# A graph-attention kernel on one core: ScalarE's wait for V's last stores moved from its first comparison of the loop to the first head's end

## The chip, the cores and the metric

The kernel runs on one core of a Trainium2 chip. The metric is the device time of one execution in microseconds (us). The program is launched once and computes everything, from the inputs in HBM to the output in HBM. The engines that matter are PE (TensorE, the matrix engine; PEld is its weight load), ACT (ScalarE), DVE (VectorE), POOL (GpSimd) and SP, which issues nearly all transfers. Engines run side by side, each through its own list of instructions in order, and wait for each other by semaphores.

## The reference

There are 6144 nodes with 512 features, 8 heads of 64 features each, and a mask `adj` of 6144 x 6144.

```python
h = jnp.einsum('ni,hif->hnf', x, W)
s1 = jnp.einsum('hnf,hf->hn', h, a1)
s2 = jnp.einsum('hnf,hf->hn', h, a2)
scores = jax.nn.leaky_relu(s1[:, :, None] + s2[:, None, :], negative_slope=0.2)
scores = jnp.where(adj[None] > 0, scores, -9e15)
att = jax.nn.softmax(scores, axis=-1)
out = jnp.einsum('hnm,hmf->hnf', att, h)
out = jnp.transpose(out, (1, 0, 2)).reshape(N, NHEADS * OUT_FEATS)
x = _layernorm(x + jax.nn.elu(out), axis=-1)
```

## The kernel before, in words

The exponential of a leaky ReLU is one product of a row factor and a column factor where s1 + s2 is positive, and another product where it is negative. So no exponential is taken per pair of nodes. For each pair the kernel only needs the sign, as a mask, and two matrix products: one with the "positive" mask times one set of column-weighted features, one with the "negative" mask times another set. The weighted features are called V, in two parts (high and low halves in 16 bits) for each sign. The masks are bytes read as 8-bit floats.

**The prologue.** x is turned and multiplied by W, tile by tile (48 tiles of 128 nodes). For tile t, PE makes the features (line 1124), DVE and ACT scale and split them (lines 785, 795 and 798 on DVE, 585, 590 and 591 on ACT, function `h_tile`). The results of two tiles are gathered in one of three staging areas, in the buffers `z`, `adjt` and `shared`. SP stores each pair to `v_scratch` in HBM (line 422), and the semaphores `v_stored[0]` and `v_stored[1]` count those stores in turn. DVE's last step on a tile counts `lo_made`. Meanwhile `adj` is loaded in units, cast to bytes by DVE (line 722) and turned by a transposing DMA (line 374). Three of the six comparisons of head 0 (segments 0 to 2) are already made in the prologue, between tiles.

**The loop.** It has 48 "heads" n: 6 blocks of 1024 rows times 8 attention heads. Each has 6 segments s of 8 tiles. For each segment q = 6n + s:
- ACT and DVE compare the row scores with the column scores, 8 instructions in all, mostly 6 or 7 on ACT (line 540) and 1 or 2 on DVE (line 809).
- DVE's `take_positive` (line 823) makes the positive mask, `take_negative` (line 831) the negative one, 2.2 us each.
- PE does 128 matmuls (line 1148), 16 sums over 8 tiles, in six PSUM banks. The head's last segment goes bank by bank, so that the first half of the sums is ready before the second.

At a head's end ACT copies the low part of the sums out of PSUM into `raw`, which lies in `z`, in two halves (`low_parts`, line 615). DVE adds the high part to it (`join`, line 864). PE may start the next head once the first `join` has freed its first three banks. These are placed inside the next head: on ACT the first half comes after the comparisons of segment 1, on DVE the first `join` comes after `take_positive(n, 1)`.

What sets the order around the change is the program text itself, a list for each engine. On DVE the order at segment s is: `take_positive(n, s)`; the first `join` where s is 1; a cast (line 722) where s is odd; the comparisons of segment s + 1; the second `join` where s is 1; `take_negative(n, s)`. On ACT it is the comparisons of segment s, and `low_parts` where s is 1 and 2. A comparison of segment q waits until the mask buffer of segment q - 4 has been used (`pos_used`, `neg_done`), `take_negative` waits until PE is done with segment q - 2 (`seg_used`), and segment 0 of a head also waits for its row scores (`s1b_loaded`, loaded into `s1b` or the start of `z` by line 467). SP loads V for a head in three pieces (line 415): head 0's pieces come from `v_scratch` once the stores of them are in.

The wait that the change moves is at lines 643 to 645, just before ACT's loop: `lo_made` at its end value and both `v_stored` at theirs, that is, until every pair of V is in HBM. Its reason is that `raw` overlaps the staging area in `z`.

Of the kernel before, what the change touches and what calls it, by code (L numbers as in the profile page):

```python
# [41 lines left out]
def bass_gat(nc, x, adj, W, a1, a2, out):  # L42
    N, K = x.shape
    NH, _, D = W.shape
    NT = N // P
    KC = K // P
# [19 lines left out]
    with ctx:  # L66
# [3 lines left out]
        def sem(name):  # L70
            return ctx.enter_context(nc.semaphore(name))
# [157 lines left out]
        lo_made = sem("lo_made")  # L229
        v_stored = [sem("v_stored0"), sem("v_stored1")]  # L230
# [306 lines left out]
        def _(act):  # L537
# [67 lines left out]

            def low_parts(n, half):
                if half == 0:
                    act.wait_ge(half_summed, n + 1)
                    if n:
                        act.wait_ge(added, n)  # L610
                else:
                    act.wait_ge(seg_used, (n + 1) * NSEG)
                banks = ps[:, 3 * half:3 * half + 3, 0:PER_BANK * REG].rearrange("p b (r f) -> p b r f", f=REG)
                dst = raw[:, 9 * half:9 * half + 9].rearrange("p (b r) f -> p b r f", b=3)
                act.activation(dst, banks[:, :, :, D1:REG], ACT.Copy, scale=1.0 / LO  # L615
                               ).then_inc(low_b if half else low_a, 1)
# [23 lines left out]
                act.activation(lx[i % 2], lx[i % 2], ACT.Identity, bias=lshift[:, i % 2:i % 2 + 1],  # L640
                               scale=lscale[:, i % 2:i % 2 + 1]).then_inc(ln_normed, 1)

            act.wait_ge(lo_made, 2 * NT)
            for e in range(2):
                act.wait_ge(v_stored[e], NT // 4 * 16)
            for n in range(NHEADS):
                b, h = n // NH, n % NH
                for s in range(NSEG):
                    if n or s >= MADE:
                        q = n * NSEG + s  # L650
                        if s == 0:
                            act.wait_ge(s1b_loaded[n % 2], (n // 2 + 1) * 16)
                        if q >= 4:
                            act.wait_ge(pos_used, q - 3)
                            act.wait_ge(neg_done, q - 3)
                        for c in ACT_TILES[s]:
                            if s == 2 and n and c == 2:
                                low_parts(n - 1, 1)
                            if q in LN_NORM and c == 3:
                                normalise_rows(LN_NORM[q])  # L660
                            if s == NSEG - 1 and n and c == 3:
                                negative_part(n - 1)
                            i = compare(n, s, c)
                        i.then_inc(cmp_act, 1)
                    if s == 1 and n:
                        low_parts(n - 1, 0)
            low_parts(NHEADS - 1, 0)
            negative_part(NHEADS - 1, 0, HALVES[0])
            low_parts(NHEADS - 1, 1)
# [610 lines left out]
```

## Time and profile before

| | |
|---|---|
| median of 3 runs | 2411.84 us (2411.19 to 2413.12) |
| profiled execution, its own time | 2411.99 us |
| its span in the trace | 2410.2 us |
| PE busy | 2356.2 us, 98% of the span |
| DVE busy | 2225.2 us, 92% |
| ACT busy | 2209.5 us, 92% |
| POOL busy | 692.7 us, 29% |
| chain that ended last | PE line 1148 82%, ACT line 540 4% |

The chain is followed back from the last instruction to what released it, step by step. An engine's idle time is given with what ended it. All times in the rows are from the span's start.

### The profile page before, as it was taken

Reading aid. Unit: us, or ns where it says so; the run is one execution under the profiler, and the core shown is the slowest. Engines: PE = TensorE matmul, PEld = TensorE weight load, DVE = VectorE, ACT = ScalarE, POOL = GpSimd, SP = SyncE. Lnnn points to the kernel's source line nnn. Section 1 sums busy time; section 2 is a strip of 40 time slices with the busy share of each in tenths; the row PEclk is TensorE's granted clock in tenths of the full one; section 3 lists DMA queues with packets and bytes.
Section 4 is the critical chain, followed back from the end, with each engine's and each line's share of the span. In section 5 each row is a group of like instructions: output and inputs, shape, how many; then the busy total and the mean of one; then the engine's idle time right before and its main releaser. Section 6 shows DMA issues by size and latency. Waiting matters only on the chain.

```text
span 2410.2 us, 83632 instructions
## 1 busy us (share of the span) xinstructions
PE 2356.2 (98%) x37640; PEld 2214.3 (92%) x37640; DVE 2225.2 (92%) x2086; ACT 2209.5 (92%) x2600; POOL 692.7 (29%) x688
## 2 busy tenths in 40 slices
PE   7999989999999999999999999999999999999996
PEld 3444589999999999999999999999999999999996
DVE  6477899999999999999999999999999999999996
ACT  3287799999999999999999999999999999999995
POOL 0000000000024352442533524425335244453550
PEclk9999999999999999999999999999999999999998
DMA  9699996776977768978678977788888889424221
GB/s 280 181 253 290 277 259 177 218 205 191 316 208 214 233 193 246 322 204 246 199 221 249 278 242 219 207 234 269 269 219 205 238 218 268 173 77 156 86 82 41
DMA packets 460488, 521.86 MB, mean 217 GB/s; under 512 B 208976, under 2 KB 381008, under 8 KB 441680
## 3 DMA queue, kind: packets, MB, share of 16 engines
q1 hardware_dynamic: 455680, 514.92, 73.9%
q8 instruction: 296, 4.85, 0.8%
q10 hardware_dynamic: 4448, 1.57, 0.3%
q14 instruction: 64, 0.52, 0.1%
HBM read 398.20 MB, written 80.48 MB: 199 GB/s over the span
## 4 chain that ended last, share of the span: by engine, by line
PE 82%; ACT 5%; DMA 3%; DVE 2%; SPq 1%; issue 1%; ACTq 0%; DVEq 0%
PE ps L1148 82%; ACT shared L540 4%; DMA v_scratch<-shared 1%; DMA v_scratch<-adjt 1%; SPq L374 1%; DMA v_scratch<-z 1%; DMA adjt<-adj_f 0%; DVE shared L823 0%; DVE shared L798 0%; ACT adjt L585 0%; DVE adjt L798 0%; SPq L359 0%; ACT shared L585 0%; DVE z L798 0%; DVE shared L809 0%
## 5 line engine op out<-in xcount | busy, mean ns | idle before, releaser
L1148 PE MATMUL ps<-shared 128*128 128x130 f16 x36864 | 2100.9, 220 | 10.7 <-DVE z L864 4.4
L1148 PEld LDWEIGHTS ps<-shared 128*128 128x128 fp8e4 x36864 | 2099.7, 97 | 12.5 <-DVE shared L823 7.8
L540 ACT ACTIVATE shared<-z,n 128x1024 int8<-128x1024 f32 x912 | 959.9, 1138 | 0.0
L540 ACT ACTIVATE shared<-s1b,n 128x1024 int8<-128x1024 f32 x899 | 946.6, 1139 | 8.6 <-DMA v_scratch<-shared 8.6
L823 DVE TENSOR_TENSOR shared<-shared,adjt 128x2048 int32<-128x2048 int32 x288 | 659.4, 2290 | 69.7 <-ACT shared L540 66.3
L831 DVE TENSOR_TENSOR shared<-shared,adjt 128x2048 int32<-128x2048 int32 x288 | 657.7, 2284 | 3.5 <-PE ps L1148 3.3
L1234 POOL TENSOR_SCALAR lt<-lmv 128x1 f32<-128x1 f32 x40 | 108.7, 2719 | 1490.8 <-DVE lmv L912 1490.8
L722 DVE TENSOR_SCALAR adj_f<-adj_in 128x2048 uint8<-128x2048 int32 x144 | 175.8, 1221 | 20.5 <-DMA adjt<-adj_f 20.3
L809 DVE TENSOR_SCALAR shared<-s1b,sc 128x1024 int8<-128x1024 f32 x253 | 180.7, 750 | 0.0
L1124 PE MATMUL ps<-shared 128*128 128x512 f32 x384 | 169.0, 600 | 4.7 <-ACT z L585 2.3
L809 DVE TENSOR_SCALAR shared<-z,sc 128x1024 int8<-128x1024 f32 x240 | 171.5, 749 | 0.0
L1124 PEld LDWEIGHTS ps<-shared 128*128 128x128 f32 x384 | 72.7, 191 | 99.4 <-issue 86.7
L615 ACT ACTIVATE z<-ps 128x585 f32<-128x585 f32 x96 | 63.3, 659 | 68.2 <-PE ps L1148 68.2
L1242 POOL TENSOR_TENSOR lt<-lt 128x1 f32<-128x1 f32 x120 | 120.4, 1003 | 9.4
L1240 POOL TENSOR_TENSOR lt<-lscale 128x1 f32<-128x1 f32 x120 | 119.9, 999 | 9.6
L1246 POOL TENSOR_TENSOR lscale<-lscale,lt 128x1 f32<-128x1 f32 x120 | 116.6, 971 | 10.0
L1244 POOL TENSOR_SCALAR lt<-lt 128x1 f32<-128x1 f32 x120 | 101.9, 849 | 10.5
L864 DVE TENSOR_TENSOR z<-ps,z 128x585 f32<-128x585 f32 x96 | 72.9, 759 | 9.5 <-ACT z L615 8.9
L1237 POOL TENSOR_SCALAR lscale<-lt 128x1 int32<-128x1 int32 x40 | 58.7, 1466 | 3.2
L874 DVE TENSOR_TENSOR z<-z,ac 128x1040 f32<-128x1040 f32 (+1 forms) x49 | 59.4, 1213 | 0.1
L585 ACT ACTIVATE z<-ps,z 128x64 f32<-128x64 f32 x192 | 41.7, 326 | 10.8 <-DVE z L785 10.8
L1084 PE MATMUL ps<-shared,Wa 128*16 128x512 f32 x96 | 45.0, 613 | 2.6 <-DVE Wa L714 2.6
(108 smaller groups left out, 766.3 us busy)
## 6 DMA issues: line engine op xcount, KB each, us to landing
shared<-v_scratch SPq DMA_DIRECT2D x144, 1040.0 KB, 7.7
adj_in<-in_adj_dram SPq DMA_DIRECT2D x144, 1024.0 KB, 8.0
adjt_scratch<-z SPq DMA_DIRECT2D x120, 256.0 KB, 7.3
adjt<-adjt_scratch SPq DMA_DIRECT2D x30, 1024.0 KB, 8.0
v_scratch<-z SPq DMA_DIRECT2D x12, 1040.0 KB, 7.5
z<-in_x_dram SPq DMA_DIRECT2D x48, 256.0 KB, 4.8
s1b<-negs_scratch SPq DMA_DIRECT2D x24, 512.0 KB, 6.5
z<-negs_scratch SPq DMA_DIRECT2D x24, 512.0 KB, 6.5
```

The lines of the kernel that those rows point to most:

```text
L540: return act.activation(cmp_i8[(n * NSEG + s) % 4][:, c // 2, c % 2], s1b[n % 2], ACT.Sign, bias=n2[:, h, s * SEG + c:s * SEG + c + 1])
L722: dve.tensor_scalar(adj_f8[:, g % 2], adj_in[:, g % 2], 0.0, float(ONE_F8), ALU.is_gt, ALU.mult).then_inc(adj_cast, 1)
L809: i = dve.tensor_scalar(cmp_i8[q % 4][:, c // 2, c % 2], s1b[n % 2], sc[:, NH + h, s * SEG + c:s * SEG + c + 1], -1.0, ALU.is_lt, ALU.mult)
L823: dve.tensor_tensor(cmp32[q % 4], cmp32[q % 4], adjt32[:, s * SW:(s + 1) * SW], ALU.bitwise_and).then_inc(pos_done, 1)
L831: dve.tensor_tensor(neg32[s % 2], cmp32[q % 4], adjt32[:, s * SW:(s + 1) * SW], ALU.bitwise_xor).then_inc(neg_done, 1)
L1124: i = pe.matmul(ps[:, 2 + t % 4], xT[:, t, c], Wsb[:, c], start=(c == 0), stop=(c == KC - 1))
L1148: return pe.matmul(ps[:, r // PER_BANK, at:at + REG], m[:, c // 2, c % 2, t * P:(t + 1) * P], V[hp][:, s * SEG + c, sg], start=first, stop ...
L1234: pool.tensor_scalar(v, lmv[:, 1:2], EPS, None, ALU.add).then_inc(ln_step, 1)
L1240: pool.tensor_tensor(rr, r, r, ALU.mult).then_inc(ln_step, 1)
L1242: pool.tensor_tensor(rr, rr, half, ALU.mult).then_inc(ln_step, 1)
L1244: pool.tensor_scalar(rr, rr, 1.5, None, ALU.add).then_inc(ln_step, 1)
L1246: pool.tensor_tensor(r, r, rr, ALU.mult).then_inc(ln_step, 1)
```

## The change

ACT's three waits stood ahead of its loop over the heads. They now stand in `low_parts`, in the first call of it (head 0, first half), ahead of the copy that overwrites the staging area. No instruction of any engine is added, taken away or put in another place, apart from what carries the waits. After the change the lines below it are 4 and then 1 higher in number (`low_parts` copies at line 619).

```diff
@@ -605,6 +605,10 @@
             def low_parts(n, half):
                 if half == 0:
+                    if n == 0:
+                        act.wait_ge(lo_made, 2 * NT)
+                        for e in range(2):
+                            act.wait_ge(v_stored[e], NT // 4 * 16)
                     act.wait_ge(half_summed, n + 1)
                     if n:
                         act.wait_ge(added, n)
@@ -640,9 +644,6 @@
-            act.wait_ge(lo_made, 2 * NT)
-            for e in range(2):
-                act.wait_ge(v_stored[e], NT // 4 * 16)
             for n in range(NHEADS):
                 b, h = n // NH, n % NH
                 for s in range(NSEG):
```

ScalarE's list before the change, from the last tile's two copies (lines 590 and 591) to the comparisons of segment 4 (line 540 is a comparison; those that read `s1b` are head 0's, those that read `z` head 1's):

```order
L590 ACTIVATE shared<-shared 128x8x64 [waits h_free]
L591 ACTIVATE shared<-shared 128x8x64
L540 ACTIVATE shared<-s1b,n 128x1024 [waits v_stored1,v_stored0,lo_made]
L540 ACTIVATE shared<-s1b,n 128x1024 x5
L540 ACTIVATE shared<-s1b,n 128x1024 [waits neg_done,pos_used]
L540 ACTIVATE shared<-s1b,n 128x1024 x6
```

Here the first comparison of the loop carries the three waits. In the changed kernel the same place reads:

```order
L590 ACTIVATE shared<-shared 128x8x64 [waits h_free]
L591 ACTIVATE shared<-shared 128x8x64
L540 ACTIVATE shared<-s1b,n 128x1024 x6
L540 ACTIVATE shared<-s1b,n 128x1024 [waits neg_done,pos_used]
L540 ACTIVATE shared<-s1b,n 128x1024 x6
```

The six comparisons of segment 3 wait for nothing. Further down, ScalarE's list before the change at the end of head 0, where the comparisons of head 1's segments 0 and 1 stand ahead of the copy of `low_parts` (line 615):

```order
L540 ACTIVATE shared<-z,n 128x1024 [waits neg_done,pos_used,s1b_loaded1]
L540 ACTIVATE shared<-z,n 128x1024 x6
L540 ACTIVATE shared<-z,n 128x1024 [waits neg_done,pos_used]
L540 ACTIVATE shared<-z,n 128x1024 x5
L615 ACTIVATE z<-ps 128x585 [waits half_summed]
L540 ACTIVATE shared<-z,n 128x1024 [waits neg_done,pos_used]
L540 ACTIVATE shared<-z,n 128x1024
L615 ACTIVATE z<-ps 128x585 [waits seg_used]
```

The first copy waits for half of the head's sums and for nothing else. The same place in the changed kernel (the copy is line 619 there):

```order
L540 ACTIVATE shared<-z,n 128x1024 [waits neg_done,pos_used,s1b_loaded1]
L540 ACTIVATE shared<-z,n 128x1024 x6
L540 ACTIVATE shared<-z,n 128x1024 [waits neg_done,pos_used]
L540 ACTIVATE shared<-z,n 128x1024 x5
L619 ACTIVATE z<-ps 128x585 [waits v_stored1,half_summed,v_stored0,lo_made]
L540 ACTIVATE shared<-z,n 128x1024 [waits neg_done,pos_used]
L540 ACTIVATE shared<-z,n 128x1024
L619 ACTIVATE z<-ps 128x585 [waits seg_used]
```

The first copy out of PSUM now carries the moved waits beside its own for `half_summed`. Thirty-two comparisons stand ahead of it that stood behind them.

## Rows read from the trace of the kernel before

**Rows 1.** The page's first part: busy time of each engine, share, instructions.

```profile
PE 2356.2 (98%) x37640; PEld 2214.3 (92%) x37640; DVE 2225.2 (92%) x2086; ACT 2209.5 (92%) x2600; POOL 692.7 (29%) x688
```

**Rows 2.** Chain of waits: start us, duration us, what; 288 to 2258 us.

```profile
288.98 7.69 DMA v_scratch<-shared
...
332.40 0.77 DVE z L864
...
333.42 1034.34 PE ps L1148 x18170
...
1368.13 714.52 PE ps L1148 x12550
...
2126.62 131.31 PE ps L1148 x2304
```

**Rows 3.** Timeline of ACT, 296 to 331 us: start, duration, instruction [idle before <-releaser].

```profile
296.77 19.87 ACT L540 ACTIVATE shared<-s1b,n 128x1024 int8<-128x1024 f32 x19 [8.63 <-DMA v_scratch<-shared]
...
330.06 0.64 ACT L615 ACTIVATE z<-ps 128x585 f32<-128x585 f32 x1
```

**Rows 4.** Timeline of DVE, 303 to 333 us, same columns.

```profile
303.15 2.29 DVE L823 TENSOR_TENSOR shared<-shared,adjt 128x2048 int32<-128x2048 int32 x1 [5.14 <-ACT shared L540]
305.36 1.22 DVE L722 TENSOR_SCALAR adj_f<-adj_in 128x2048 uint8<-128x2048 int32 x1
...
310.43 2.29 DVE L823 TENSOR_TENSOR shared<-shared,adjt 128x2048 int32<-128x2048 int32 x1 [0.98 <-ACT shared L540]
...
316.67 2.29 DVE L823 TENSOR_TENSOR shared<-shared,adjt 128x2048 int32<-128x2048 int32 x1 [0.42 <-ACT shared L540]
318.88 1.22 DVE L722 TENSOR_SCALAR adj_f<-adj_in 128x2048 uint8<-128x2048 int32 x1
...
320.68 2.28 DVE L831 TENSOR_TENSOR shared<-shared,adjt 128x2048 int32<-128x2048 int32 x1
323.95 2.29 DVE L823 TENSOR_TENSOR shared<-shared,adjt 128x2048 int32<-128x2048 int32 x1 [0.99 <-ACT shared L540]
...
330.19 2.29 DVE L823 TENSOR_TENSOR shared<-shared,adjt 128x2048 int32<-128x2048 int32 x1 [0.42 <-ACT shared L540]
```

**Rows 5.** Timeline of PE, 287 to 400 us, same columns.

```profile
287.01 15.26 PE L1148 MATMUL ps<-shared 128*128 128x130 f16 x264 [1.11 <-ACT shared L585]
305.50 15.97 PE L1148 MATMUL ps<-shared 128*128 128x130 f16 x256 [3.23 <-DVE shared L823]
323.11 7.50 PE L1148 MATMUL ps<-shared 128*128 128x130 f16 x128 [1.64 <-DVE shared L831]
333.42 66.75 PE L1148 MATMUL ps<-shared 128*128 128x130 f16 x1170 [2.81 <-DVE z L864]
```

**Rows 6.** Timeline of SP's issues, 290 to 299 us, same columns.

```profile
290.01 6.66 SPq L374 DMA_TRANSPOSE adjt<-adj_f  x1
296.77 1.00 SPq L415 DMA_DIRECT2D shared<-v_scratch  x2
297.81 0.43 SPq L467 DMA_DIRECT2D z<-negs_scratch  x1
298.29 0.43 SPq L359 DMA_DIRECT2D adj_in<-in_adj_dram  x1
298.76 9.46 SPq L374 DMA_TRANSPOSE z<-adj_f  x1
```

**Rows 7.** DMA view, issues near 290.0, 296.8, 297.8, 298.3, 298.8: us to landing.

```profile
adjt<-adj_f SPq DMA_TRANSPOSE x1, 10.5
...
shared<-v_scratch SPq DMA_DIRECT2D x1, 1040.0 KB, 7.5
...
z<-negs_scratch SPq DMA_DIRECT2D x1, 512.0 KB, 10.2
...
adj_in<-in_adj_dram SPq DMA_DIRECT2D x1, 1024.0 KB, 12.7
...
z<-adj_f SPq DMA_TRANSPOSE x1, 13.1
```

**Rows 8.** Windows: A:B, length, busy by engine, PEclk, DMA share, GB/s.

```profile
302.30:305.50 3.20, 0.00 (x0) 0.00 (x1) 2.35 (x2) 3.20 (x4) 0.00 (x0) 0.89 0.99 415
305.50:321.50 16.00, 15.97 (x256) 15.79 (x256) 14.59 (x11) 16.00 (x16) 0.00 (x0) 0.92 1.14 322
330.60:333.40 2.80, 0.01 (x1) 0.01 (x1) 2.80 (x3) 2.80 (x5) 0.00 (x0) 1.00 0.66 169
```

## The prediction, made before the changed kernel ran

> **What bounds the kernel now.** I read the page's busy shares first: PE is busy 98% of the span, DVE and ACT 92% each [rows 1]. Averages of that kind do not say what the start of the loop is worth, so the chain of waits came next. From 333.42 us on, the chain is one unbroken run of matmuls, 1034.34 us and then 714.52 us of them, and it is on PE again from 2126.62 us [rows 2]. So whatever makes the matmuls of head 1 start earlier than 333.42 should move the whole rest by as much, and what happens ahead of that point counts only through that start. Ahead of it the chain goes back through DVE's first join at 332.40 to the last store of V, which lands at 288.98 + 7.69 = 296.67 [rows 2].
>
> Then the timelines of the three engines. The reader is to see in ACT's that it stands idle for 8.63 us until 296.77, released by that store [rows 3], that is from 288.14 on. DVE's next piece of work that needs ACT, take_positive of segment 3, starts at 303.15 after 5.14 us of idling for ACT, and four more of ACT's results come 0.98, 0.42, 0.99 and 0.42 us late for DVE [rows 4]. PE pauses three times: 3.23 us ahead of segment 3, 1.64 us ahead of segment 5, 2.81 us ahead of head 1 [rows 5]. So in this stretch ACT is behind DVE, and DVE behind PE.
>
> **What goes.** The wait itself, 8.63 us of ACT. Everything ACT does up to its first copy out of PSUM could come 8.63 us earlier. Nothing else in its list stops it: segment 3 has no wait of its own left, and for segments 4 and 5 the masks four segments back belong to segments 0 and 1. PE's run of 264 matmuls from 287.01 is the last 8 of segment 0 and all of segments 1 and 2 [rows 5], so PE is through segment 1 by about 287.01 + 136 x 57.8 ns = 294.9, while ACT comes to segment 5 about 13 comparisons of 19.87 / 19 = 1.05 us after 288.14, at 301.7.
>
> **What is late next.** I walked DVE's list from 298.01 (303.15 less the 5.14), since DVE is the engine that releases head 1. Its own work between there and the first join stays what it is; only its idle pieces can go. They sum to 5.14 + 0.98 + 0.42 + 0.99 + 0.42 = 7.95 us [rows 4]. That is less than ACT's 8.63, so the gain can't be the whole wait. New waits that could take their place, one by one:
> - The cast that stood at 305.36 would come at 305.36 - 5.14 = 300.22. It needs the byte buffer that the transposing transfer issued at 290.01 [rows 6] still reads, and this lands 10.5 us later [rows 7], at 300.51. With some 0.1 us for the release, the cast waits 0.4 us. This is the one new wait that I price on the path.
> - take_positive of segment 4: ACT would be ready at 310.43 - 8.63 = 301.80, DVE arrives at 310.43 - 5.14 - 0.98 + 0.4 = 304.71. No wait, 2.9 us to spare.
> - take_positive of segment 5: ACT 308.04, DVE 310.53. 2.5 us to spare. It also needs the transposes through the one issued at 290.01, landed by 300.51.
> - The cast at 318.88: DVE arrives at 318.88 - 6.54 + 0.4 = 312.74. Its load was issued at 298.29 and takes 12.7 us, to 310.99; the transpose it waits for was issued at 298.76 and takes 13.1, to 311.86 [rows 6, 7]. 0.9 us to spare.
> - ACT's first comparison of head 1 needs its row scores, issued at 297.81 and landing 10.2 us later, at 308.01 [rows 6, 7]. ACT arrives at 296.77 + 19.87 - 8.63 = 308.01 at the latest, so it may lose 0.1 to 0.2 us there. I carry 0.15 on ACT's side.
> - take_positive of head 1's segment 0: ACT 323.95 - 8.63 + 0.15 = 315.47, DVE 323.95 - 7.53 + 0.4 = 316.82. 1.3 us to spare.
> - take_positive of head 1's segment 1: ACT 330.19 - 8.63 + 0.15 = 321.71, DVE 330.19 - 7.95 + 0.4 = 322.64. 0.9 us to spare.
> - PE's own work: segment 3 can start when PE ends segment 2, at 287.01 + 15.26 = 302.27, since the mask is made by 298.01 + 2.29 = 300.3. Three segments are 384 matmuls; at the later pace of 66.75 us / 1170 = 57.05 ns they take 21.9 us, at the pace of 7.50 / 128 = 58.6 ns they take 22.5 [rows 5]. PE ends head 0 at 324.2 to 324.8. The piece of V for segments 4 and 5 was issued at 296.77 and takes 7.5 us [rows 6, 7], to 304.3, before segment 4 starts near 309.7.
> - take_negative of segment 5 comes at 320.68 - 6.54 + 0.4 = 314.54 [rows 4] and needs segment 3 out of PE, by 309.7. It ends 2.28 us later, at 316.8, and PE reaches segment 5 between 302.27 + 256 x 57.05 ns = 316.9 and 317.3. That is just in time; a tenth of a wait here would only move PE's end of head 0, which has a microsecond to spare.
>
> **The moved waits where they are now.** They sit on ACT's copy that stood at 330.06 [rows 3] and comes near 321.5. The store that they wait for landed at 296.67 and nothing of the change touches it: SP issues it as before. So the waits are met 25 us before ACT asks. Behind them stand head 1's comparisons and DVE's join, none of which feels it. The copy's real condition is half of segment 5 on PE: about 317.0 + 72 x 57 ns = 321.1, at the slower pace 321.5, so it may be held by a few tenths. DVE reaches the join only at 322.64 + 2.2 = 324.85, when this copy, 0.64 us long, has been over for 2 us.
>
> **The sum.** The join comes at 332.40 - 7.95 + 0.4 = 324.85, and head 1 starts on PE 1.02 us later, as before (333.42 - 332.40): at 325.87, after PE's own end of 324.8. The gain is 7.95 - 0.4 = 7.55 us. The second join needs ACT's second copy, behind PE's last matmul of the head at 324.8, so by 325.5, and DVE comes there near 328.0. Head 1 therefore meets the same backlog that it had. After that PE has no pause to give back until 1367.76, so the gain carries: 2411.99 - 7.55 = 2404.44 for an execution like the profiled one. That one is 0.15 above the median of the runs shown, so I predict a median of 2404.3.
>
> The bounds of the unknown costs: if the cast does not wait at all, 7.95, and 2403.9. The transposes' own landings here run from 10.5 to 13.1 us after issue [rows 7]; if the one issued at 290.01 took the longer time, the cast would wait 3.0 instead of 0.4 and the gain would be 4.95, or 2406.9.
>
> **A point about the matrix clock.** Between 302.3 and 305.5 PE did nothing, and its granted clock was 0.89 on average over that stretch and 0.92 over the next 16 us [rows 8]: it fell from its 2.4 GHz level to the 1.2 GHz one towards the end of the pause and stayed there a while. The 256 matmuls took 15.97 us there against 256 x 57.05 ns = 14.60, so 1.37 us went to it. The 2.8 us pause ahead of head 1 left the clock at 1.00 [rows 8]. In the sum the longest pause of PE becomes 325.87 - 324.5 = 1.4 us, so no fall is counted. The Trainium skill ("TensorE: Matmul & The Clock Gate", section "HAM oscillation — how this bites in real kernels") holds that pauses between groups of matmuls drop the clock and that the next group then starts at the lower one. By that rule alone the shortened pause could still meet a drop at head 1's start, where it is on the path; the pause of 2.8 us there does not agree with it, the one of 3.2 us does.
>
> **The rivals.**
> - *A transfer takes ACT's place.* The transfers landing around 300 and 312 us hold DVE's casts for longer than 0.4 us. For it: the casts now follow them by under 1 us, and the DMA engines are full in this stretch, a share of 0.99 and 1.14 [rows 8]. Against it: their issues all stand ahead of anything the change moves. Price as above, 2.6 us more: 2406.9.
> - *The gain is given back.* ACT and DVE, at 92% busy [rows 1], fall behind PE later, or something with a clock of its own (transfers of adj, row normalisation on POOL) sets the pace, or ACT was in truth not ready at 288.14. Then the time stays at 2411.8. Against it: the runs of 1034 and 714 us on PE without a stop [rows 2].
> - *Slower: the clock.* The pause ahead of head 1 meets a fall of the clock and the backlog on PE's side lasts. From the row above, 16.00 x 0.16 = 2.6 us at the lower level cost 1.37 us, so 0.53 us for each. One such fall costs 1.4 and leaves a gain of 6.2, or 2405.7. To be slower by 0.2% (4.8 us), 7.55 + 4.8 = 12.4 us must be lost, that is 23 us at the lower level, half of head 1. It decides the sign only from 14 us on. The time would be 2416.6. PE runs without a pause there, which speaks against it.
>
> **How the numbers follow.** My forecast, a gain of 6.2 to 7.95, has a chance of 0.78; a transfer in ACT's place 0.10; the gain given back in most part 0.09; slower 0.03. For 8 in 10 I take the forecast with its noise (the runs before spread from -0.65 to +1.28 around their median) and most of the transfer rival: 2403.2 to 2407.0. What a measurement here can tell from no change is 0.2%, or 4.8 us, so faster means below 2407.0. Of the transfer rival about two thirds is below that. Faster 0.86, within 0.2% 0.11, slower 0.03.
>
> **What would show it.** In the changed kernel's profile ACT's idle time of 8.63 us before its first loop comparison is gone, and that comparison starts near 288.1. DVE's take_positive of segment 3 starts near 298.0 with no idle time put down to ACT. The cast after it waits 0.2 to 0.6 us for a transfer. PE has no pause of 3 us at 302, its clock stays at 1.00 there, and head 1 starts at 325.5 to 326.3 behind a pause of 1 to 2 us. The copy that carries the waits is held by PE if by anything, not by a store. I am wrong if head 1 starts later than 328, if PE's long run after it is broken, or if ACT's first comparison waits for something new.

## The result, and the profile after

| | before | after |
|---|---|---|
| median | 2411.19 us (2409.84 to 2413.12, 5 runs) | 2401.99 us (2399.28 to 2403.30, 5 runs) |
| ratio, 95% interval | | 0.9961, 0.9949 to 0.9974 |
| profiled execution | 2411.99 us, span 2410.2 us | 2402.52 us, span 2400.7 us |
| head 1's first matmul | 333.42 us | 323.20 us |

The change made the kernel faster by 9.2 us by this comparison; its interval is 6.3 to 12.3 us. The forecast was 2404.3 with a range of 2403.2 to 2407.0. The direction and the mechanism held. The measured median lies 1.2 us below the range: the gain was sized 0.5 us too small, and the range allowed too little for the spread between executions.

The timeline of ACT after the change (start, duration, instruction, [idle before <-releaser]) answers to [rows 3]:

```profile
285.34 0.61 ACT L591 ACTIVATE shared<-shared 128x512 f16<-128x512 f32 x1
285.86 19.86 ACT L540 ACTIVATE shared<-s1b,n 128x1024 int8<-128x1024 f32 x19
305.83 13.63 ACT L540 ACTIVATE shared<-z,n 128x1024 int8<-128x1024 f32 x13
319.37 0.64 ACT L619 ACTIVATE z<-ps 128x585 f32<-128x585 f32 x1
```

The idle time of 8.63 us is gone, and the copy that now carries the moved waits (line 619) shows no idle time either. The timeline of DVE answers to [rows 4]:

```profile
293.55 2.28 DVE L832 TENSOR_TENSOR shared<-shared,adjt 128x2048 int32<-128x2048 int32 x1
295.75 2.28 DVE L824 TENSOR_TENSOR shared<-shared,adjt 128x2048 int32<-128x2048 int32 x1
298.32 1.23 DVE L723 TENSOR_SCALAR adj_f<-adj_in 128x2048 uint8<-128x2048 int32 x1 [0.28 <-DMA adjt<-adj_f]
...
319.98 2.28 DVE L824 TENSOR_TENSOR shared<-shared,adjt 128x2048 int32<-128x2048 int32 x1
322.19 0.76 DVE L865 TENSOR_TENSOR z<-ps,z 128x585 f32<-128x585 f32 x1
```

All five waits for ACT are gone. One new wait has come, 0.28 us for the transpose, at the place where it was forecast. The chain of waits of the changed kernel (start us, us, what) shows who sets head 1's start now. These are its rows just ahead of head 1:

```profile
317.87 0.06 DVE shared L832
317.93 2.06 issue
319.98 0.09 DVE shared L824
320.07 2.11 issue
322.19 0.77 DVE z L865
322.95 0.25 issue
```

It is DVE's own list, piece after piece. The chain begins only at 305.94 us, so it does not show by itself that the store is out of it. DVE's timeline shows that: from the end of the prologue to the join it has no idle time but the 0.28 us. The timeline of PE answers to [rows 5]:

```profile
284.83 37.15 PE L1149 MATMUL ps<-shared 128*128 128x130 f16 x648 [1.63 <-ACT shared L585]
323.20 1034.34 PE L1149 MATMUL ps<-shared 128*128 128x130 f16 x18170 [1.22 <-DVE z L865]
1358.43 758.23 PE L1149 MATMUL ps<-shared 128*128 128x130 f16 x13318 [0.89 <-issue]
2116.92 175.01 PE L1149 MATMUL ps<-shared 128*128 128x130 f16 x3072 [0.27 <-DVE z L865]
2293.23 87.59 PE L1149 MATMUL ps<-shared 128*128 128x130 f16 x1536 [1.29 <-DVE z L865]
```

Head 0 now runs without a pause to its end at 321.98 (284.83 + 37.15). One pause, of 1.22 us, is left ahead of head 1. The windows of the stretch in which the clock had fallen before [rows 8] read (length, busy by engine, PEclk, DMA share, GB/s):

```profile
302.30:305.50 3.20, 3.20 (x60) 3.20 (x58) 3.20 (x4) 3.20 (x4) 0.00 (x0) 1.00 1.07 391
305.50:321.50 16.00, 16.00 (x284) 15.97 (x282) 16.00 (x11) 15.89 (x17) 0.00 (x0) 1.00 1.14 313
```

302.30 to 305.50 is where PE stood still before. It works there now, at a clock of 1.00.

**Where the 9.5 us between the two profiled spans came from.** Head 1 starts 333.42 - 323.20 = 10.22 us earlier. SP's timeline splits this. The last store of V, ahead of everything that the change moves, was issued at 288.98 us before (the store's row in [rows 2]) and here at:

```profile
286.80 0.36 SPq L422 DMA_DIRECT2D v_scratch<-shared  x1
```

So 2.18 us lay in the prologue, and 10.22 - 2.18 = 8.04 us between the store's issue and head 1. I call that stretch D: 333.42 - 288.98 = 44.44 us before, 323.20 - 286.80 = 36.40 after. Later 0.52 us went the other way (the pause near 1358 us is 0.89 here and was 0.37, an "issue" pause with no releaser), and 0.2 us in the tail: 10.22 - 0.52 - 0.2 = 9.5.

### The profile page after: what moved, and what is told of

Its sections match the earlier page's. It is cut to its first block, busy times and chain, and to the rows that moved or that the text cites. A ratio compares the mean times of both kernels' runs of the same rounds, so it can differ in the third digit from the quotient of the medians.

```text
span 2400.7 us, 83633 instructions
## 1 busy us (share of the span) xinstructions
PE 2352.8 (98%) x37640; PEld 2212.7 (92%) x37640; DVE 2224.2 (93%) x2086; ACT 2209.8 (92%) x2600; POOL 692.0 (29%) x688
## 4 chain that ended last, share of the span: by engine, by line
PE 82%; ACT 3%; DVE 1%; issue 1%; DVEq 0%; ACTq 0%
PE ps L1149 82%; ACT shared L540 3%; DVE shared L824 0%; DVE shared L832 0%; ACT adj_in L639 0%; DVE z L865 0%; DVE shared L810 0%; ACT shared L644 0%; DVE stats L918 0%; ACT z L628 0%; DVE z L875 0%; ACT z L619 0%; DVE adj_f L723 0%; DVE z L877 0%; DVE z L886 0%
## 5 line engine op out<-in xcount | busy, mean ns | idle before, releaser
L1235 POOL TENSOR_SCALAR lt<-lmv 128x1 f32<-128x1 f32 x40 | 97.7, 2443 | 1481.3 <-DVE lmv L913 1481.3
L1247 POOL TENSOR_TENSOR lscale<-lscale,lt 128x1 f32<-128x1 f32 x120 | 122.6, 1022 | 10.0
L1245 POOL TENSOR_SCALAR lt<-lt 128x1 f32<-128x1 f32 x120 | 116.2, 969 | 10.5
L585 ACT ACTIVATE z<-ps,z 128x64 f32<-128x64 f32 x192 | 41.7, 325 | 11.3 <-DVE z L786 11.2
L1075 PE MATMUL ps<-id,z 128*128 128x128 f32 x192 | 30.1, 301 | 16.4 <-DMA z<-in_x_dram 8.7
```

The lines of the kernel that those rows point to most:

```text
L1235: pool.tensor_scalar(v, lmv[:, 1:2], EPS, None, ALU.add).then_inc(ln_step, 1)
L1245: pool.tensor_scalar(rr, rr, 1.5, None, ALU.add).then_inc(ln_step, 1)
L1247: pool.tensor_tensor(r, r, rr, ALU.mult).then_inc(ln_step, 1)
```

## The experiments

Theory A: the change is worth what D shows, 8.04 us, and DVE's own list is what bounds D now. The rest is prologue that varies by itself. The rivals: B, the change also shortens the prologue; ACT's start sets D, microsecond for microsecond; or PE's own end of head 0, or its clock, does. All runs below have a profile; the table at the end of this section holds D for each. A gain by time is the median of the kernel before, run beside the other, less the other's median.

### Both kernels again

No edit: the kernel before and the changed kernel, as they are.

> The kernel before, once more, for a second profile and five more times. Let D be the time from the issue of V's last store (line 422) to head 1's first matmul; it was 333.42 - 288.98 = 44.44 us before and 323.20 - 286.80 = 36.40 us after, so the change made 8.04 us there, and the other 2.18 us of head 1's earlier start lay in the prologue, ahead of anything that was moved. Theory A (the prologue's transfers vary from execution to execution): D is 44.4 again within 0.3, and the issue of the last store falls anywhere between 286 and 290 us. Theory B (the change shortens the prologue itself): the issue is at 289.0 within 0.5 again. Time: ratio 1.000 to the kernel before by both.

> The changed kernel, once more. Theory A (prologue varies by itself): D = 36.4 within 0.3, the issue of V's last store anywhere between 286 and 290 us, and the median over the rounds 8.0 us under the kernel before (ratio 0.9967). Theory B (the change shortens the prologue): the issue at 286.8 within 0.5 again and the median 9.2 to 10.2 us under (ratio 0.9960).

Measured: the kernel before 2412.02 us (ratio 0.9999, 0.9990 to 1.0008). The changed kernel 2404.18 us against 2411.82, 7.6 us faster (0.9971, 0.9958 to 0.9983), where 8.0 was expected. SP's timeline and PE's, first of the kernel before:

```profile
292.69 0.36 SPq L422 DMA_DIRECT2D v_scratch<-shared  x1
...
337.08 1034.34 PE L1148 MATMUL ps<-shared 128*128 128x130 f16 x18170 [2.81 <-DVE z L864]
```

and of the changed kernel:

```profile
289.53 0.36 SPq L422 DMA_DIRECT2D v_scratch<-shared  x1
...
325.92 1792.40 PE L1149 MATMUL ps<-shared 128*128 128x130 f16 x31488 [1.22 <-DVE z L865]
```

D is 44.39 and 36.39, within 0.05 us of the first pair. The last store's issue moved by 3.7 us in one kernel and by 2.7 in the other, without an edit. It fell even outside the 286 to 290 that I had written for the kernel before. B does not hold as it was put: the issue did not come back at 286.8, and the changed kernel's second prologue (289.53) ended later than the first one of the kernel before (288.98). With two profiles of the kernel before, a small difference in the mean can't be excluded, but the change moves nothing ahead of the last store. The changed kernel's second profile also has no pause near 1358 us.

### ACT waits for less

Two kernels put back a part of the wait at the loop's start. In the first ACT waits for DVE's last step on V, in the second for the last but one store.

```diff
 # the first kernel
+            act.wait_ge(lo_made, 2 * NT)
             for n in range(NHEADS):
 # the second kernel
+            act.wait_ge(v_stored[0], NT // 4 * 16)
             for n in range(NHEADS):
```

> The changed kernel with ScalarE waiting at the loop's start for DVE's last step on V alone (lo_made), not for the stores. That step ends at the issue of the last store, so ACT starts 0.9 us later than in the changed kernel. Theory A1 (DVE's own list sets head 1's start, ACT has slack): take_positive of head 1's segment 1 had ACT ready 0.5 us ahead of DVE, and ACT lost 0.1 to 0.2 us to its row scores anyway, so at most 0.3 us shows: D = 36.4 to 36.7. Theory A2 (ACT's start sets it, each us of ACT's wait is a us of the end): D = 37.3.

> The changed kernel with ScalarE waiting at the loop's start for the last but one store of V (v_stored[0] at its end value), not the last. That store is issued some 4.9 us ahead of the last one and takes 7.5 us, so ACT starts about 2.6 us after the last store's issue, 3.5 us later than in the changed kernel and 5.2 us earlier than before. Theory A1 (DVE's list sets the start until ACT's slack of 0.5 to 0.9 us is gone, then ACT does): before, D was ACT's start (7.79 us after the last issue) plus 36.65; so D = 2.6 + 36.65 = 39.2, a gain of 5.2 us over before. Rival (only the first comparison's lateness counts, since DVE takes segment 3 no earlier than 298.0): D stays at 36.4 to 36.9, a gain of 7.5 to 8.

Measured: 2404.65 us for the first (0.9965, 0.9952 to 0.9979), 2407.16 for the second (0.9980, 0.9971 to 0.9989). The first has D = 38.08, beyond both expectations, 36.4 to 36.7 and 37.3. DVE's timeline of it shows why:

```profile
302.86 1.23 DVE L724 TENSOR_SCALAR adj_f<-adj_in 128x2048 uint8<-128x2048 int32 x1 [1.95 <-DMA adjt<-adj_f]
```

Head 0's cast waited 1.95 us and not 0.28. Its transpose, issued 1.03 us after the last store in both, landed 12.1 us after issue here and 10.4 in the changed kernel's first profile (issue, us to landing; first this kernel, then the changed one):

```profile
adjt<-adj_f SPq DMA_TRANSPOSE x1, 12.1
```

```profile
adjt<-adj_f SPq DMA_TRANSPOSE x1, 10.4
```

That is 1.7 us, and D grew by 38.08 - 36.40 = 1.68. So a wait inside DVE's list costs its whole length, as theory A wants, but this run alone could not tell ACT's part.

The second kernel settles ACT's part from the other side. ACT started late enough to bind, and its timeline and PE's read:

```profile
293.91 19.87 ACT L540 ACTIVATE shared<-s1b,n 128x1024 int8<-128x1024 f32 x19 [4.40 <-DMA v_scratch<-z]
...
330.56 1034.34 PE L1150 MATMUL ps<-shared 128*128 128x130 f16 x18170 [2.81 <-DVE z L866]
```

330.56 - 293.91 = 36.65 us, exactly what lay between ACT's start and head 1 in the kernel before (333.42 - 296.77). The store took 8.6 us from issue to landing and not the 7.5 that I had written, so D is 40.21 and not 39.2. The rival that only the first comparison's lateness counts falls: DVE waited for ACT at four places (0.91, 0.39, 0.99 and 0.41 us) and for the transpose, again 12.1 us after issue, at a fifth (1.01 us). ACT started 3.56 us after the last store's issue and not 7.79, 4.23 us earlier, and D is 44.44 - 40.21 = 4.23 us shorter: one for one, as long as ACT binds. By time the gain is 4.7 us.

### Is it the kernel or the execution that makes the transpose late?

No edit: the changed kernel a third time, and the kernel that waits for `lo_made` a second time, one execution each.

> The changed kernel, a third profile, to see whether the transpose that head 0's cast waits for lands 10.4 us after its issue (as in two profiles of this kernel) or about 12.1 us (as in three profiles of other kernels). If the landing varies from execution to execution, either may show, and D (issue of V's last store to head 1's first matmul) follows it: 36.4 or 38.1. If it hangs on the kernel, it is 10.4 and D = 36.4.

> The kernel in which ScalarE waits for lo_made at the loop's start, a second profile. If the transpose's landing varies from execution to execution, it may land at 10.4 us now and D is then 36.4 to 36.7; if waiting 0.9 us on ScalarE is what made it late, it is 12.1 us and D = 38.1 again.

Measured: 2403.80 and 2404.12 us. The transpose landed after 10.2 and 10.1 us, D is 36.22 and 36.66. The same kernel had 12.1 before and has 10.1 now, so the landing varies with the execution. Over the 13 profiles it was 10.0 to 10.5 us in eight and 11.9 to 12.2 in five, and nothing between. The three profiles of the changed kernel and the two of the kernel before all had the early landing. Why there are two values was not found. With the early landing ACT's slack can be read too, in DVE's timeline of the second:

```profile
322.40 2.29 DVE L825 TENSOR_TENSOR shared<-shared,adjt 128x2048 int32<-128x2048 int32 x1 [0.42 <-ACT shared L540]
```

Counted from the last store's issue, ACT started 0.9 us later than in the changed kernel, and D rose by only 0.26 to 0.44 over 36.40 and 36.22. Against the former it stayed within the 0.3 that had been expected. ACT is just binding here, by 0.42 us. So in the changed kernel ACT has about half a microsecond to spare, and DVE binds.

### The cast, 2.9 us later in DVE's list

```diff
-                    if b < NB - 1 and s % 2:
+                    if b < NB - 1 and s % 2 and (n, s) != (0, 3):
                         cast_unit(UNITS + UPH * n + s // 2)
 ...
                         take_negative(n, s)
+                    if (n, s) == (0, 3):
+                        cast_unit(UNITS + UPH * n + s // 2)
```

> The changed kernel, with DVE's cast of head 0's segment 3 moved behind take_negative of that segment, 2.9 us later in DVE's list. D is the time from the issue of V's last store to head 1's first matmul. In four profiles that cast either waited 0.26 to 0.28 us for its transfer (D 36.40 and 36.39) or 1.01 and 1.95 us (where the transpose landed 12.1 us after its issue and not 10.4; D 38.08 with ScalarE waiting for lo_made). Theory A1 (DVE's own list sets head 1's start, and a wait in it costs its full length): with the cast away from its transfer the wait of 0.28 us and the 0.08 us of overlap that any wait costs are gone, D = 36.40 - 0.36 = 36.04, whether the transpose lands after 10.4 or 12.1 us. Rival (ACT or PE now sets the start): D stays at 36.4. Time: within 0.5 us of the changed kernel's, 8.0 to 8.4 us under the kernel before.

Measured: 2401.49 us against 2411.12 (0.9961, 0.9948 to 0.9975). PE's timeline:

```profile
322.30 1034.34 PE L1151 MATMUL ps<-shared 128*128 128x130 f16 x18170 [0.94 <-DVE z L865]
```

D = 322.30 - 286.22 = 36.08, with the transpose landing late, after 11.9 us. The expectation was 36.04 whatever the transpose does. I estimate that in the changed kernel that landing would have given 37.9 (36.40 + 1.5, from 11.9 - 10.4). The gain by time, 9.6 us, lies above the 8.0 to 8.4 that were expected, but its interval is 6.0 to 12.5 us, so it can't tell 0.3 us.

### The join ahead of take_positive

In DVE's list the join that releases head 1 stood behind a take_positive of 2.2 us that PE needs only 7 us later. Three kernels put it first: for head 1 alone, for the three heads where PE paused for a join (1, 42 and 46) together with the later cast, and for all heads. This is the edit of the first; the others differ in the heads that they name.

```diff
                         if n or s >= MADE:
+                            if s == 1 and n in (1,):
+                                join(n - 1, 0)
                             take_positive(n, s)
-                        if s == 1 and n:
+                        if s == 1 and n and not (n in (1,)):
                             join(n - 1, 0)
```

> The changed kernel, with the first join of head 0 ahead of take_positive of head 1's segment 1 in DVE's list, for that head alone. Theory A1: DVE's list had the join behind a piece of work that PE does not need yet. ACT's copy ended at 320.01, DVE is free at 320.0, so the join ends near 320.8, and head 1 starts as soon as PE is done with head 0 (321.98 in the changed kernel's profile), with no pause: D = 321.98 - 286.80 = 35.2, 1.2 us less; time 9.2 us under the kernel before (0.9962). If the transpose lands late as in two of the profiles, D is 36.7 to 37.0. Rival (the clock or PE's own end sets it): the pause of 1.2 us stays, D = 36.4.

> Both together, and the join first also for the heads 42 and 46, where PE paused 0.27 and 1.29 us for it in all profiles so far. Theory A1: no pause of PE from head 0's first matmul of segment 1 to the tail: D = 35.2 however the transpose lands, the two later pauses gone, so 1.2 + 0.27 + 1.29 = 2.8 us less than the changed kernel, 10.8 us under the kernel before (0.9955). Rival (ACT is what is late at those two heads, and its copy comes behind PE's end): the later pauses stay, D = 35.2, 9.2 us under.

> The changed kernel, with the first join ahead of take_positive in every head. Theory A1 (join early is right where DVE is late, and elsewhere DVE waits for ACT's copy some 2.5 us, which comes out of its idle time of about 2 us per head): PE's long run stays unbroken, D = 35.2 if the transpose lands early, all three pauses gone, 10.5 us under the kernel before. Rival (DVE has too little idle time where rows are normalised, 98% busy there, and PE meets late masks): pauses of PE appear between 680 and 2300 us, and the time is 2 us or more above that of the kernel with three heads changed.

Measured: 2400.82 us (0.9956, 0.9942 to 0.9970), 2399.79 (0.9951, 0.9938 to 0.9965) and 2399.54 (0.9951, 0.9937 to 0.9965), all against 2411.12. The gains by time are 10.3, 11.3 and 11.6 us where 9.2, 10.8 and 10.5 were expected, each well within its interval. In the first the transpose landed late, after 12.2 us. DVE's cast waited 2.13 us, PE itself paused 0.60 and 0.96 us inside head 0, and D was 37.08, just above the 36.7 to 37.0 written for that case. There was no pause ahead of head 1, which starts after the first 128 matmuls of the last row here:

```profile
304.72 11.06 PE L1151 MATMUL ps<-shared 128*128 128x130 f16 x192 [0.60 <-DVE shared L832]
316.74 1041.88 PE L1151 MATMUL ps<-shared 128*128 128x130 f16 x18298 [0.96 <-DVE shared L832]
```

PE's timeline of the second, and then of the third:

```profile
285.42 41.24 PE L1153 MATMUL ps<-shared 128*128 128x130 f16 x720 [1.69 <-ACT shared L585]
326.82 1030.22 PE L1153 MATMUL ps<-shared 128*128 128x130 f16 x18098 [0.15 <-DVE z L865]
1357.68 1020.57 PE L1153 MATMUL ps<-shared 128*128 128x130 f16 x17926 [0.64 <-issue]
```

```profile
286.74 2091.71 PE L1151 MATMUL ps<-shared 128*128 128x130 f16 x36744 [1.75 <-ACT shared L585]
```

In the second the pauses at 2117 and 2293 us are gone. Head 1 starts after 648 of the first 720 matmuls, at 285.42 + 37.15 = 322.57, so D = 35.19 as forecast. What is left is 0.15 us for the second join. In the third PE runs 36,744 matmuls in one piece, all that are left from the last 8 of head 0's segment 0 on. The rival, late masks in the heads with row normalisation, did not come. DVE's idle time only changed its place, as the table of waits shows (us in total, times, longest), for the changed kernel and then for the join first in all heads:

```profile
DVE shared L824 <- ACT shared L540: 58.9, 112, 1.6
```

```profile
DVE z L865 <- ACT z L619: 63.7, 46, 7.3
...
DVE shared L824 <- ACT shared L540: 13.9, 20, 1.6
```

The last kernel has both the join first in all heads and the later cast:

> The first join ahead of take_positive in every head, and head 0's cast of segment 3 behind take_negative. D = 35.2 whatever the transpose does, no pause of PE for a join anywhere, so 0 to 0.4 us under the kernel with three heads changed: 11.3 to 11.7 us under the kernel before. Rival (late masks in the heads with row normalisation): at or above the time of the kernel with three heads changed.

Measured: 2401.21 us against 2413.55 (0.9954, 0.9940 to 0.9967), that is 12.3 us faster, where 11.3 to 11.7 were expected. PE's timeline:

```profile
287.15 41.26 PE L1153 MATMUL ps<-shared 128*128 128x130 f16 x720 [1.64 <-ACT shared L585]
328.91 2050.57 PE L1153 MATMUL ps<-shared 128*128 128x130 f16 x36024 [0.51 <-DVE z L865]
```

The transpose landed after 12.2 us and D was still 35.19: head 1 started after 648 of the first 720 matmuls, at 287.15 + 37.15 = 324.30, and the last store had been issued at 289.11. The expectation of no pause for a join anywhere missed: PE paused 0.51 us inside head 1, for the second join. ACT had waited 0.51 us for head 1's row scores, and its first copy out of PSUM and both joins came later by about as much as this wait was longer than in the kernel with three heads (0.51 against 0.14 us). With every start counted from the last store's issue, the copy came 0.37 us later there, and PE's pause was 0.36 us longer.

The last three kernels can't be told apart by time: their gains are 11.3, 11.6 and 12.3 us. The changed kernel's were 9.2 and 7.6 us, measured beside other runs of the kernel before, and the intervals overlap. The profiles are sharper once the prologue is left out. From the last store's issue to the span's end it is 2121.2 and 2121.3 us in the two profiles of the kernel before, 2113.9, 2112.5 and 2113.4 in the changed kernel's three, and 2110.8, 2109.2 and 2109.9 in those of the last three kernels.

| kernel | last store issued | head 1 starts | D | transpose landed after |
|---|---|---|---|---|
| before | 288.98 | 333.42 | 44.44 | 10.5 |
| before, again | 292.69 | 337.08 | 44.39 | 10.4 |
| changed | 286.80 | 323.20 | 36.40 | 10.4 |
| changed, again | 289.53 | 325.92 | 36.39 | 10.4 |
| changed, third | 288.64 | 324.86 | 36.22 | 10.2 |
| ACT waits for lo_made | 289.67 | 327.75 | 38.08 | 12.1 |
| the same, again | 288.97 | 325.63 | 36.66 | 10.1 |
| ACT waits for one store less | 290.35 | 330.56 | 40.21 | 12.1 |
| cast later | 286.22 | 322.30 | 36.08 | 11.9 |
| join first, head 1 | 287.20 | 324.28 | 37.08 | 12.2 |
| join first, three heads; cast later | 287.38 | 322.57 | 35.19 | 10.4 |
| join first, all heads | 288.71 | 323.89 | 35.18 | 10.0 |
| join first, all heads; cast later | 289.11 | 324.30 | 35.19 | 12.2 |

## Why the prediction came out as it did

- **What bounds the kernel, and that the gain carries.** Right. PE's long run after head 1's start has the same length, 1034.34 us, in both kernels.
- **ACT's wait is not the bound of the gain, DVE's list is.** Right, and shown from both sides: with ACT early, ACT's slack hides its lateness (D 36.66 at 0.9 us later); with ACT late, D follows it one for one (36.65 us from its start). The prediction gave ACT 0.9 us to spare ahead of the last take_positive; the runs show about half a microsecond.
- **The sum, 7.95 - 0.4 = 7.55.** The mechanism was right and the term 7.95 was too small. It is the sum of five idle times as the timeline gives them, each counted from the recorded end of the instruction before. But DVE's instructions start 0.08 us before the recorded end of the one ahead when nothing holds them (2.20 us from start to start, 2.28 long). So each wait that goes gives 0.08 us more than its idle time, 5 x 0.08 = 0.4, and the new wait for the cast costs 0.28 + 0.08 = 0.36. 7.95 + 0.4 - 0.36 = 8.0, and D shows 8.04. The cast's 0.4 had been right by that. The third profile bears it out: there the cast starts 0.19 us late by the starts, too little to be listed as idle time, and D is 36.22.
- **The row scores.** The 0.1 to 0.2 us of ACT for them showed as 0.11 (305.83 against 285.86 + 19.86), and up to 0.54 in other executions. It never reached head 1's start; with the join first it reached the second join, as the 0.51 us of the last kernel show.
- **The moved waits themselves, and the clock.** Right: the copy that carries them waited for no store in any profile. PE has no pause of 3 us, and the clock is 1.00 all through head 0. It is also 1.00 in the pause ahead of head 1 and in the 76.8 us after it, so no fall was met there. The kernel before, run again, paused 3.18 us at the same place and its clock fell again. The first two rows are the pause and the 16 us after it, the third is the pause ahead of head 1:

```profile
305.97:309.16 3.19, 0.01 (x1) 0.00 (x1) 2.35 (x2) 3.19 (x4) 0.00 (x0) 0.93 1.00 419
309.16:325.30 16.14, 16.09 (x256) 15.92 (x256) 14.73 (x11) 16.14 (x16) 0.00 (x0) 0.91 1.14 319
334.20:337.10 2.90, 0.09 (x3) 0.05 (x2) 2.90 (x3) 2.90 (x5) 0.00 (x0) 1.00 0.61 175
```

The prediction read the Trainium skill too widely here. The waits in the example of that section ("TensorE: Matmul & The Clock Gate", section "HAM oscillation — how this bites in real kernels") are about 3 to 5 us each. So the pause of 2.8 us at a clock of 1.00 does not speak against it.
- **The range.** This is the step that failed. Its lower end, 2403.2, was the largest gain, 7.95 us, and 0.65 us of noise, and both were too small. The gain that D shows is already 8.04. The noise was taken from three runs of the kernel before that spread by 1.9 us; the changed kernel's five runs spread by 4.0. The median lies 2.3 us below the forecast. Of this, 0.65 us is the kernel before, whose median moved from 2411.84 to 2411.19 with two more runs, and 0.5 us is the gain, 8.04 and not 7.55. The other 1.2 us the traces of this comparison do not place.
- **What the spread is.** In the profiles it is mostly the prologue. Its end spreads by 6.5 us over all 13 (286.22 to 292.69), by 2.7 over the changed kernel's three and by 3.7 over the two of the kernel before, while the time from there to the end stays within 1.4 us for one kernel. That the same spread moved the untraced runs is likely but not shown: by that sum the two fastest, 2399.3 us, would need a last store near 284 to 285 us, earlier than any profile has it. The second comparison had a gain of 7.6 us. Over the 11 runs of the changed kernel in both comparisons the median is 2403.49, and over the 27 of the kernel before beside them 2411.34, a difference of 7.9, near where D puts it (8.4 with the 11 runs of the kernel before, run again, counted in). The changed kernel's two medians, 2401.99 and 2404.18, lie 2.2 us apart; the range had left 1.1 us below the forecast.
- **The signs named ahead.** ACT's first comparison and take_positive were put near 288.1 and 298.0 us and came at 285.86 and 295.75, and head 1 was put at 325.5 to 326.3 and came at 323.20. All but at most 0.5 us of that is the prologue's 2.18 us. The signs that name no moment came as written: the cast's wait of 0.28 us, the pause of 1.22 us ahead of head 1, a granted clock of 1.00.
- **The rival "a transfer takes ACT's place"** had a chance of 0.10 and a price of 2.6 us. The late landing came in five of 13 profiles, though in none of the changed kernel's three. Where the cast stood exposed to it, it cost 1.7 us with the wait for `lo_made` and 1.9 with the join first for head 1 (a cast's wait of 1.95 and 2.13 us against 0.28). In the kernel before, the cast started 15.35 us after the transpose's issue, and a landing after 12.2 us would not have held it. So the change lays the kernel open to it, in some executions and not in others. How many of the timed runs met it is not known.

## What to carry to other kernels

When a wait goes, walk the list of the engine next in line, with every start taken from the last start and not from the recorded end, and let each piece begin at the latest of its own releasers; here that gave the gain of the first pair of profiles to 0.05 us. Measure such a gain from the last instruction that the change leaves alone to the first one that sets the rest, since the stretch ahead of it can vary by more than the gain that is left to explain. Then ask what stands ahead of the releasing instruction in its engine's list without being needed as early: moving the join by one place was worth 1.0 to 1.2 us at head 1 and 1.6 us at two later heads.

## What the runs showed of the hardware that was not expected

- The prologue, whose instructions no edit changed, ended anywhere from 286.2 to 292.7 us (the last store's issue) on a span of 2400.
- A transposing transfer in a full stretch (DMA share 1.1) landed either 10.0 to 10.5 or 11.9 to 12.2 us after issue, eight and five times, and not in between. The cause stays open.
- PE's "issue" pause near 1358 us, with no releaser in the trace, varies from none to 0.89 us with the execution; once there was a second one, 0.32 us near 1011 us.
